# Eight depths by 8192 pixels per MLP chunk, a 2048-column first activation and a third shared bank

**Profiler page.** The page is one execution under the profiler, slowest core; times in us unless marked ns, Lnnn a source line. Parts: engine busy times, 40 slices in busy tenths (PEclk is TensorE's granted clock), DMA queues, the critical chain, the costliest instruction groups (busy, mean ns, idle before and its releaser), DMA issues. The chain is left out here.

```text
span 9326.0 us, 448546 instructions
## 1 busy us (share of the span) xinstructions
PE 8848.9 (95%) x199690; PEld 3696.6 (40%) x199690; DVE 8762.5 (94%) x9984; ACT 8085.3 (87%) x12777; POOL 5789.8 (62%) x2583
## 2 busy tenths in 40 slices
PE   7999999999999999999999999899999999999999
PEld 4555555555555555555555555311111111111111
DVE  6999999999999999999999999899999999999998
ACT  6888888888887888888888888699999999999999
POOL 6999999999999999999999999400000000000000
PEclk9999999999999999999999999899999999999999
DMA  4333333333333333333333333211111111111110
GB/s 116 98 94 90 85 82 87 99 99 95 85 83 83 96 94 96 86 88 77 87 88 83 87 84 82 58 32 32 34 34 32 32 31 32 34 32 32 34 34 19
DMA packets 394249, 638.98 MB, mean 69 GB/s; under 512 B 98016, under 2 KB 98626, under 8 KB 391810
## 3 DMA queue, kind: packets, MB, share of 16 engines
q1 hardware_dynamic: 389184, 608.56, 25.1%
q10 hardware_dynamic: 2498, 0.95, 0.0%
q0 software_dynamic: 640, 0.77, 0.0%
HBM read 270.15 MB, written 71.30 MB: 37 GB/s over the span
## 5 line engine op out<-in xcount | busy, mean ns | idle before, releaser
L1087 DVE TENSOR_TENSOR_SCAN arena<-arena,carried,ps 128x512 f32<-128x512 f32 x3968 | 4758.3, 1260 | 284.9 <-PE ps L505 271.4
L934 POOL TENSOR_TENSOR arena<-arena 128x1024 f32<-128x1024 f32 x2048 | 4799.9, 2394 | 89.8 <-PE ps L516 35.4
L1152 DVE SCALAR_TENSOR_TENSOR arena<-arena,neg_p 128x512 f32<-128x512 f32 x4096 | 2748.1, 744 | 0.1
L804 ACT ACTIVATE arena<-arena,a_neg 128x512 f32<-128x512 f32 x4096 | 2662.3, 710 | 15.7 <-DVE arena L1087 8.9
L505 PE MATMUL ps<-arena 64*32 64x128 f32 x131072 | 2306.2, 275 | 71.9 <-DVE arena L1087 41.7
L505 PEld LDWEIGHTS ps<-arena 64*32 64x32 f32 x131072 | 1848.2, 106 | 1197.1 <-DVE arena L1087 666.4
L873 ACT ACTIVATE arena<-ps,b2t 128x1024 f32<-128x1024 f32 (+1 forms) x2048 | 2076.2, 1077 | 201.1 <-PE ps L637 193.7
L637 PE MATMUL ps<-arena,w2s 32*32 32x512 f32 x32768 | 1549.3, 600 | 115.2 <-ACT arena L873 102.9
L879 ACT ACTIVATE arena<-ps,bm 128x1024 f32<-128x1024 f32 x1024 | 1165.6, 1138 | 2.0 <-PE ps L648 2.0
L648 PE MATMUL ps<-arena,m 64*32 64x512 f32 x16384 | 1127.4, 600 | 3.3 <-ACT arena L879 0.9
L516 PE MATMUL ps<-arena,sel 128*32 128x512 f32 x8192 | 1012.1, 611 | 66.5 <-POOL arena L934 60.9
(11 more groups left out here) (138 smaller groups left out, 5738.2 us busy)
## 6 DMA issues: line engine op xcount, KB each, us to landing
arena<-arena SPq DMA_DIRECT2D x4096, 64.0 KB, 2.4
arena<-c_d SPq DMA_DIRECT2D x1024, 128.0 KB, 3.3
xr<-in_x SPq DMA_DIRECT2D x128, 256.0 KB, 3.2
x_d<-xr SPq DMA_DIRECT2D x128, 256.0 KB, 3.3
xs<-x_d SPq DMA_DIRECT2D x128, 256.0 KB, 4.2
xr<-x_d SPq DMA_DIRECT2D x128, 256.0 KB, 3.7
out<-arena SPq DMA_DIRECT2D x128, 256.0 KB, 2.4
xs<-in_x SPq DMA_DIRECT2D x96, 256.0 KB, 3.2
```

The lines of the kernel that those rows point to most:

```text
L804: A(dA[(UNITS * t + m) % DR][:, gi, :], drep[:, e, :], ACT.Exp, scale=a_neg[:, e, 2 * gp + gi:2 * gp + gi + 1]).then_inc(s_dA, 1)
L934: nc.gpsimd.tensor_tensor(hc[m % CR], H[:, m % HR, :, :], crep[:, 2 * gp:2 * gp + 2, :], ALU.mult).then_inc(s_ch, 1)
L1087: V.tensor_tensor_scan(H[:, m % HR, gi, :], dA[(UNITS * t + m) % DR][:, gi, :], dbu[m % 2].rearrange("p (l g) -> p g l", g=2)[:, gi, :], 0 ...
L1152: m = V.scalar_tensor_tensor(out=t1[k % 4][:, q, :], in0=g[par], scalar=neg_p[:, i:i + 1], in1=gs_[par], op0=ALU.max, op1=ALU.add)
```

**Starting point.**

- measured time, median of 3 runs: 9322.48 us (9307.45 to 9324.88)
- span of the profiled execution: 9326.0 us
- window of 3300 us in the MLP stage (6000 to 9300), busy: TensorE / VectorE / ScalarE: 3188.18 / 3148.14 / 3110.72 us
- granted TensorE clock in that window; in 5700 to 6000: 1.00; 0.91 of full speed
- `mm2` in that window: 32320 matmuls, 1525.1 us busy
- `mm3` in that window: 16160 matmuls, 1112.0 us busy
- `mm4` in that window: 4040 matmuls, 538.8 us busy
- `leaky2` of ScalarE, 1024 columns: 1767 instructions, 1901.5 us busy
- `leaky2` of ScalarE, 512 columns: 253 instructions, 185.0 us busy
- `leaky2` of VectorE, second instruction (L1163): 253 instructions, 692 ns each

**Reference program.**

```python
f = _lrelu(_conv1x1(x, sw1, sb1))            # 128 -> 64
f = _lrelu(_conv1x1(f, sw2, sb2))            # 64 -> 32
f = _conv1x1(f, sw3, sb3)                    # 32 -> 16 features of a pixel
pts = linspace(-1, 1, 128)                   # depth points
h = _lrelu(_conv1x1([f, pts], mw1, mb1))     # 17 -> 32, for each pixel and depth
h = _lrelu(_conv1x1(h, mw2, mb2))            # 32 -> 32
h = _lrelu(_conv1x1(h, mw3, mb3))            # 32 -> 16
sdf = sigmoid(_conv1x1(h, mw4, mb4))         # 16 -> 1
x = x + sdf
```

**Change tried.** A chunk is now 8 depth points x 8192 pixels. A group k is one depth point for four feature tiles (2048 columns side by side), so one scalar per partition serves all, and `leaky1` becomes one instruction. Four feature tiles serve 16 chunks; the first four are made before the first chunk, later ones as before, one in four chunks, four tiles ahead. `SHARED` gets a third group. `mm4` combines four groups' third activations (eight buffers `t3` instead of four) and runs in groups 5 and 7, and in groups 1 and 2 of the next chunk, instead of groups 3, 5, 7 and 1; the sigmoid of a chunk moves from group 2 to group 3 of the next chunk.

```diff
-SHARED = (1, 3)
+DEPTHS = P // NG
+SHARED = (1, 3, 5)
...
 # TensorE, layer1
-                    if k in (3, 5, 7):
-                        mm4(t, (k - 3) // 2)
-                    if k == 1 and not first:
-                        mm4(t - 1, NG // 2 - 1)
+                    if k in (5, 7):
+                        mm4(t, (k - 5) // 2)
+                    if k in (1, 2) and not first:
+                        mm4(t - 1, k + 1)
...
 # TensorE, before the first chunk (ScalarE and VectorE likewise)
-            first_layer(1, 0)
-            first_layer(1, 1)
-            second_layer(1)
-            third_layer(1)
+            for f in range(1, GQ + 1):
+                first_layer(f, 0)
+                first_layer(f, 1)
+                second_layer(f)
+                third_layer(f)
...
 # ScalarE
-                act.wait_ge(s_m4, t * (NG // 2) + (k // 2 - 1))
-                A(t3[k % 4], m3_ps, ACT.Prelu, bias=bm3[:, :], alpha=SLOPE).then_inc(s_t3, 1)
+                act.wait_ge(s_m4, (t - 1) * (NG // 2) + 2 * (k // 4) + 2)
+                A(t3[k], m3_ps, ACT.Prelu, bias=bm3[:, :], alpha=SLOPE).then_inc(s_t3, 1)
...
-                    if k == 2 and not first:
+                    if k == 3 and not first:
                         sdf(t - 1)
...
 # VectorE
-                for q in range(GQ):
-                    i = GQ * (NG * (n % 4) + k) + q
-                    m = V.scalar_tensor_tensor(out=t1[k % 4][:, q, :], in0=g[par], scalar=neg_p[:, i:i + 1], in1=gs_[par],
-                                               op0=ALU.max, op1=ALU.add)
-                m.then_inc(s_l1, 1)
+                i = point(n, k)
+                V.scalar_tensor_tensor(out=t1[k % 4].rearrange("p q l -> p (q l)"), in0=g[s % 2], scalar=neg_p[:, i:i + 1], in1=gs_[s % 2],
+                                       op0=ALU.max, op1=ALU.add).then_inc(s_l1, 1)
```

More of the change, by code:

```diff
@@ L37, in mamba_sdf_kernel @@
                      mw3_bd, mb3, mw4_bd, mb4, center, group_mean, ones_mean, ident, select, diagonal, pad_mask,
-                     points, points_t, same_group, out):
+                     points, same_group, out):
     B, _, N = x.shape
@@ L90, in mamba_sdf_kernel @@
         pts = sb("pts", [P, P])
-        pts_t = sb("pts_t", [P, NG * GQ])
         neg_p = sb("neg_p", [P, P])
-        b2t = sb("b2t", [P, NG * GQ])
+        b2t = sb("b2t", [P, P])
         gw = sb("gw", [P, P])
@@ L153, in mamba_sdf_kernel @@
         t2 = [over(16 + 4 * i, 4).rearrange("p (k l) -> p k l", k=GQ) for i in range(4)]
[L154 to L160, removed]
+        t3 = [over(32 + 2 * i, 2).rearrange("p (k l) -> p k l", k=2) for i in range(8)]
+        g = [over(48 + 4 * i, 4) for i in range(2)]
+        gs_ = [over(56 + 4 * i, 4) for i in range(2)]
+        f1 = [over(64 + i, 1) for i in range(2)]
+        f2 = over(66, 1)
+        sg = over(67, 1)
+        ob = [over(68 + i, 1) for i in range(2)]
         ps = ctx.enter_context(nc.psum_tensor("ps", [P, 8, L], F32))
@@ L221, in mamba_sdf_kernel @@
             (m1[:], mw1_t), (m1p[:], mw1_pt), (bm1[:], mb1), (m2[:], mw2_bd), (w2s[:], mw2_rt), (bm2[:], mb2), (m3[:], mw3_bd),
-            (bm3[:], mb3), (m4[:], mw4_bd), (bm4[:], mb4), (pts[:], points), (pts_t[:], points_t), (gmask[:], same_group),
+            (bm3[:], mb3), (m4[:], mw4_bd), (bm4[:], mb4), (pts[:], points), (gmask[:], same_group),
         ]
@@ L242, in wide, with feature_tile, point @@
         def wide(v, n):
[L244 to L249, removed]
+            b, i, depth = n // T, n % T // DEPTHS, n % DEPTHS
+            return v[b, NG * depth:NG * depth + NG, :].rearrange("d (j s) -> (d j) s", j=4 * GQ)[:, i * L:(i + 1) * L]
+        def feature_tile(f, j):
+            return xs[j], 16 * ((B - 1) * T // SR + f)
+        def point(n, k):
+            return NG * (n % DEPTHS) + k
         def extra(b, i):
@@ L342, in load_x1, with load_features @@
                 sp.dma_start(xr[place], wide(x1_d, n)).then_inc(s_x[place], 16)
[L344 to L347, removed]
+            def load_features(f, pair):
+                if f > 1:
+                    sp.wait_ge(s_f1, 2 * (f - 1) + pair + 1)
+                b, i, q = (f - 1) // (T // 4), (f - 1) % (T // 4) // GQ, (f - 1) % GQ
                 for j in (2 * pair, 2 * pair + 1):
-                    first = j * (N // 4) + i * L
+                    first = (4 * q + j) * (N // (4 * GQ)) + i * L
                     sp.dma_start(xs[j], x1_d[b, :, first:first + L]).then_inc(s_xs[j], 16)
@@ L354, in layer1 @@
                     load_x1(n + 4)
-                if n % 4 in (1, 2) and n // 4 + 3 <= NT // 4:
-                    load_features(n // 4 + 3, n % 4 - 1)
+                if n % 4 in (1, 2) and n // 4 + GQ + 2 <= NT // 4:
+                    load_features(n // 4 + GQ + 2, n % 4 - 1)
                 sp.wait_ge(s_ob, n + 2)
@@ L374, in _ @@
                 load_x1(n)
-            for pair in range(2):
-                load_features(2, pair)
+            for f in range(2, GQ + 2):
+                for pair in range(2):
+                    load_features(f, pair)
             for n in range(NT):
@@ L392, in _ @@
             pe.wait_ge(s_pt, 1)
-            mm(ps[:, 2, 0:NG * GQ], m2[:, :], pts_t[:, :], start=True, stop=True).then_inc(s_pe0, 1)
+            mm(ps[:, 2, 0:P], m2[:, :], pts[:, :], start=True, stop=True).then_inc(s_pe0, 1)
             pe.wait_ge(s_dve0, 3)
@@ L603, in first_body, with first_layer, second_layer @@
                         conv(t + 2, 1, h, a)
-            def first_layer(s, pair):
+            def first_layer(f, pair):
                 for j in (2 * pair, 2 * pair + 1):
-                    tile, loaded = feature_tile(s, j)
+                    tile, loaded = feature_tile(f, j)
                     pe.wait_ge(s_xs[j], loaded)
                 if pair == 0:
-                    pe.wait_ge(s_g, s)
+                    pe.wait_ge(s_g, f)
                 else:
-                    pe.wait_ge(s_f1l, 2 * s + 1)
+                    pe.wait_ge(s_f1l, 2 * f + 1)
                 for a in range(2):
-                    tile, _ = feature_tile(s, 2 * pair + a)
-                    m = mm(f_ps[64 * a:64 * a + 64], s1r[:, (s - 1) // (T // 4), :], tile, start=True, stop=True)
+                    tile, _ = feature_tile(f, 2 * pair + a)
+                    m = mm(f_ps[64 * a:64 * a + 64], s1r[:, (f - 1) // (T // 4), :], tile, start=True, stop=True)
                 m.then_inc(s_f1, 1)
-            def second_layer(s):
-                pe.wait_ge(s_f1l, 2 * s + 2)
+            def second_layer(f):
+                pe.wait_ge(s_f1l, 2 * f + 2)
                 for a in range(2):
@@ L622, in second_layer, with third_layer @@
                 m.then_inc(s_f2, 1)
-            def third_layer(s):
-                pe.wait_ge(s_f2l, s + 1)
+            def third_layer(f):
+                pe.wait_ge(s_f2l, f + 1)
                 mm(f_ps, gw[:, :], f2, start=True, stop=True).then_inc(s_gp, 1)
@@ L652, in mm4 @@
             def mm4(t, v):
-                pe.wait_ge(s_t3, t * NG + (2 * v + 2))
+                pe.wait_ge(s_t3, t * NG + 4 * (v // 2) + 4)
                 if v == 0:
@@ L658, in mm4 @@
                     m = mm(m4_ps[32 * quadrant:32 * quadrant + 32, :], m4[:, v, :],
-                           t3[(2 * v + quadrant // 2) % 4][:, quadrant % 2, :], start=v == 0, stop=v == NG // 2 - 1)
+                           t3[4 * (v // 2) + quadrant][:, v % 2, :], start=v == 0, stop=v == NG // 2 - 1)
                 m.then_inc(s_m4, 1)
             def layer1(n):
-                t, first, ahead = n + 1, n == 0, n // 4 + 1 < NT // 4
-                s, depth = n // 4 + 2, n % 4
+                t, first, ahead = n + 1, n == 0, n // 4 + GQ < NT // 4
+                f, part = n // 4 + GQ + 1, n % 4
                 for k in range(NG):
@@ L670, in layer1 @@
                         mm3(t - 1, NG - 1)
-                    if k in (3, 5, 7):
-                        mm4(t, (k - 3) // 2)
-                    if k == 1 and not first:
-                        mm4(t - 1, NG // 2 - 1)
+                    if k in (5, 7):
+                        mm4(t, (k - 5) // 2)
+                    if k in (1, 2) and not first:
+                        mm4(t - 1, k + 1)
                     if ahead:
[L676 to L681, removed]
+                        if k == 0 and part < 2:
+                            first_layer(f, part)
+                        if k == 0 and part == 2:
+                            second_layer(f)
+                        if k == 4 and part == 2:
+                            third_layer(f)
             group_mean(0, pp[:, 0, 0:1])
@@ L698, in _ @@
             mm3(NT, NG - 1)
-            mm4(NT, NG // 2 - 1)
+            for v in (2, 3):
+                mm4(NT, v)
         @block.scalar
@@ L855, in first_body, with first_layer, second_layer @@
                 diagonals(t + 1)
[L857 to L860, removed]
+            def first_layer(f, pair):
```

(62 more changed lines are left out.)

**Estimate beforehand.** The prediction took a loop of TensorE and ScalarE in the MLP stage to set the pace. Loop gain and start cost summed to -46 + 36 = -10 us, giving 9312 us, expected between 9258 and 9352 us.

**Outcome.** Run time stayed within half a per cent, down by 0.29%.

The kernel takes 9294.0 us (median of 7 runs, 9285.8 to 9302.51) against 9324.08 us (7 runs, 9307.45 to 9325.16) for the kernel before. The ratio is 0.9971, 95% interval 0.996 to 0.9982: faster by 0.29%, 30 us. The profiled executions have spans of 9297.9 and 9326.0 us, 28.1 us apart.

A forecast was written before the change was run, and what follows sets the result against it.

The forecast's parts named there:

- The loop of TensorE and ScalarE sets the pace: MLP stage: matmuls and evictions waiting on each other set the order, 6.48 us for two groups, 25.9 us for eight.
- one of the four layer-4 blocks leave this loop: MLP stage: with layer 4 in groups 5, 7, 1, 2, groups 3 and 4 have none; ScalarE with its sigmoid binds there.
- VectorE's gain is one that nothing waits for: First activation: one wide instruction saves 3.3 us per chunk, the third bank adds 1.4; VectorE's net 1.9 us shortens nothing.
- The third bank takes 0.43 us from ScalarE: Group 5 of each chunk: the third shared bank takes 0.43 us from ScalarE, counted as a gain on the loop.
- Four feature tiles at the start cost 36 us: Start of the MLP stage: four tiles instead of one before the first chunk, 12 us a tile, 36 us more, almost none regained.
- A gain of 0.36 us a chunk, 46 us in all: MLP loop: stepping through eight groups gives about 25.8 us a chunk, 0.36 us less, 46 us over 128 chunks.
- The way to slower: Groups 1 and 2: neighbouring layer-4 blocks make ScalarE wait, the loop wins nothing, 9358 us; slower overall had chance 0.18.

**Why the prediction was right in its direction, and short in its size.**

The forecast was 9312 us, the measured time is 9294.0. The range, 9258 to 9352 us, held the kernel before as well, and a change within 0.2% was thought likelier (0.45) than a faster kernel (0.37); the gain is 0.29%.

**The main cause.** The kernel is faster because layer 4 and the sigmoid stand in other groups of the loop. The kernel before with nothing but this order took 9268.37 us against 9323.67 (ratio 0.9938, 0.9923 to 0.9954). With the wide first activation and the three shared banks kept, but layer 4 in every second group again, the changed kernel took 9332.31 us (ratio 1.0009). The wide instruction, the third bank and the new chunk shape leave the loop as it is: with the order in place, a chunk without feature work takes 25.62 to 25.64 us with them or without.

**The loop of TensorE and ScalarE sets the pace: right.** Before, two groups took 6.48 us: the layer-2 matmuls of an even group, their eviction by ScalarE, the second half of the odd group's layer-2 matmuls that waits for it, layer 3, layer 4. The prediction had one of the four layer-4 blocks leave this loop, with ScalarE binding instead. That is so, for a reason that it did not spell out. Each pair of an even and an odd group still holds one block; what changed is that one block stands in an even group. In an odd group its 1.0 us adds to the pair. In an even group TensorE waits for ScalarE anyway: before, layer 2 of the odd group started 2.45 us after the pair's start, with 0.24 us of idle time, and took 2.00 us because its second half waited another 0.73 us for ScalarE. The block in group 2 fills this wait (first the weight load of that second half, kernel before; then the kernel after, pair from 7524.69):

```profile
7518.92 0.18 PEld L637 LDWEIGHTS ps<-arena,w2s 32*32 32x32 f32 x16 [0.73 <-ACT arena L873]
```

```profile
7526.85 1.06 PE L663 MATMUL ps<-arena,m 128*32 128x512 f32 x8
7527.85 1.29 PE L642 MATMUL ps<-arena,w2s 32*32 32x512 f32 x32
...
7529.15 1.09 PE L653 MATMUL ps<-arena,m 64*32 64x512 f32 x16
...
7530.73 1.58 PE L642 MATMUL ps<-arena,w2s 32*32 32x512 f32 x32 [0.49 <-ACT arena L880]
```

Layer 2 of group 3 now starts 3.16 us after the pair's start and takes 1.29 us: it ends at 4.45 us, as before. No block follows it; TensorE waits 0.49 us for ScalarE's eviction, and the next even group starts at 6.04 us. The pairs of a chunk take 6.49, 6.04, 6.62 and 6.48 us, 0.3 us less than four times 6.48. The feature matmuls of the kernel before show the same wait being filled: with 1.08 us of them in an even group, from 7543.63, that pair too took 6.49 us (7541.48 to 7547.97).

**VectorE's gain is one that nothing waits for: right.** With four instructions of 512 columns and two shared banks put back into the changed kernel, VectorE was busy for 3094.11 of 3200 us instead of 2901.62, and the kernel took 9300.18 us instead of 9294.0; the intervals of the two ratios, 0.9966 to 0.9984 and 0.996 to 0.9982, overlap almost wholly. The Trainium skill, on the page "VectorE: DVE Perf Modes" (section "The TRN2 errata"), says that VectorE pays a fixed extra latency per instruction, so that one large tile pays it once and many small ones each time; this case's trace agrees, 2.30 us for 2048 columns against four times 0.671, and shows as well that the saving is worth nothing off the path.

**The third bank takes 0.43 us from ScalarE, and ScalarE's work in group 5 is on the loop: wrong.** With two shared banks put back alone the kernel took 9298.04 us (ratio 0.9972 against 0.9971). ScalarE waits for layer 2 after group 5 either way, 0.34 us with two banks and 0.77 with three: without the third bank it works 0.43 us more in a chunk and waits 0.44 us less.

**Four feature tiles at the start cost 36 us: right.** The first eviction of the first chunk came 54.59 us after the group norm instead of 18.98, 35.6 us later. This is why the changed kernel keeps only part of the 55 us that the order brings. In the profiled executions it is 31.6 us longer than the kernel with the order alone (9297.9 against 9266.3): 35.7 lost at the start, 0.4 won before it, and 3.7 won from the first eviction on. The medians are 25.6 us apart; the profiled execution of the changed kernel lies 5.7 us above its median.

**A gain of 0.36 us a chunk, 46 us in all: too small; this is the term that was mis-sized.** The stage from its first eviction won 61.1 us. The mean chunk fell from 26.13 to 25.67 us, by 0.46; the prediction had about 25.8. Chunks without feature work fell from 25.93 to 25.62, so 0.31 is the loop itself; the remaining 0.15 is what the feature work no longer costs, 0.05 us a chunk on average instead of 0.20. The prediction names no change in what the feature work costs. Its working is not of one piece either: 25.8 us is 0.36 below the mean chunk of 26.2, but only 0.1 below the 25.9 of the four pairs whose durations it stepped through, and it counts on the third bank, which brought nothing. That 46 came as near to 61 as it did is in part luck. The trace of the kernel before shows the place, in a chunk with a first feature layer (ScalarE: eviction of group 1, third activation, sigmoid, eviction of group 2; then TensorE, group 3), and after it the last two in a chunk without features:

```profile
7546.25 1.71 ACT L873 ACTIVATE arena<-ps,b2t 128x1024 f32<-128x1024 f32 x2
...
7547.82 1.15 ACT L879 ACTIVATE arena<-ps,bm 128x1024 f32<-128x1024 f32 x1
...
7548.81 0.73 ACT L884 ACTIVATE arena<-ps,bm 128x512 f32<-128x512 f32 x1
...
7549.38 2.17 ACT L873 ACTIVATE arena<-ps,b2t 128x1024 f32<-128x1024 f32 x2
...
7550.69 2.01 PE L637 MATMUL ps<-arena,w2s 32*32 32x512 f32 x32 [0.49 <-ACT arena L873]
```

```profile
7523.23 2.12 ACT L873 ACTIVATE arena<-ps,b2t 128x1024 f32<-128x1024 f32 x2 [0.19 <-PE ps L637]
...
7524.49 2.00 PE L637 MATMUL ps<-arena,w2s 32*32 32x512 f32 x32 [0.21 <-ACT arena L873]
```

As the rows suggest, a feature eviction in group 0 and the sigmoid in group 2 push ScalarE's next eviction past the point where its matmuls are done: it starts without waiting, 1.41 us after the matmuls at 7547.97, where a chunk without features has 1.19 (from the matmuls at 7522.04), and TensorE waits 0.49 us for it instead of 0.21; that pair took 6.75 us (7547.97 to 7554.72) instead of 6.48. With the sigmoid two groups later (layer 4 in every second group, group 4 for the sigmoid) every chunk took 25.93 us, with feature work or without. That the sigmoid's place alone does this was not run; it was moved together with layer 4 in all kernels. Outside the mean chunk, the last interval between sigmoids is 3.4 us shorter after (20.28 instead of 23.64), since the sigmoid stands one group later in all chunks but the last, and the stretch from the first eviction to the first sigmoid 1.4 us longer; the 2.6 us before the stage were not forecast either, and nothing in the change explains them; in the six profiled executions of all kernels the norm's last ScalarE instruction starts anywhere from 5946.25 to 5952.51 us.

**The way to slower, two neighbouring layer-4 blocks that make ScalarE wait until nothing is won:** it did not come. ScalarE's wait for layer 2 was 57.3 us of 1000 after and 54.4 before, and the 38 us that the kernel lost with the blocks apart again (9332.31 against 9294.0) show the opposite sign.

**Busy shares and the path.** On the page "Perfetto Trace Analysis" (section "Identifying the Most-Contended Engine") the Trainium skill says that TensorE's busy share is not a good measure of how close it is to its limit. The trace agrees: in 3200 us of the stage TensorE was busy for 3092.85 us before and 3099.38 after, while a chunk became 0.46 us shorter.

**What to carry to other kernels.**

Where several engines are all near 95% busy, find the loop of waits that repeats and put each instruction of it into a sum; work taken from an engine beside that loop only turned into waiting here, even 3 us of every 26. Look in that loop for the place where an engine waits anyway, and put work there: layer 4's blocks, moved one or two groups later so that one of them fills such a wait, with the sigmoid behind them, won 55 us without any work removed. Count what a larger unit of work costs once, at its start, before the loop can begin; here it gave back 36 us.

**What had not been expected.**

The four feature tiles at the start run at half of TensorE's clock. The windows view of the kernel after (busy TensorE, weight loads, VectorE, ScalarE, GpSimd; granted clock, DMA share, GB/s):

```profile
5940.00:5950.00 10.00, 4.75 (x12) 1.97 (x8) 4.33 (x8) 0.37 (x2) 0.00 (x0) 0.67 0.11 35
5950.00:5960.00 10.00, 6.30 (x16) 1.25 (x16) 0.94 (x6) 1.48 (x3) 0.00 (x0) 0.50 0.88 286
...
5980.00:5990.00 10.00, 6.96 (x14) 1.12 (x10) 1.29 (x2) 1.37 (x2) 0.00 (x0) 0.50 0.28 93
...
6010.00:6020.00 10.00, 9.64 (x176) 2.06 (x176) 9.97 (x7) 9.84 (x11) 0.00 (x0) 1.00 0.01 2
```

From 5950 to 6000 us the granted clock is 0.50, the lower of its two levels, 1.2 GHz. In the 10 us before, with TensorE busy for 4.75 us, it was 0.67; in these 50 us TensorE was busy for 6.1 to 7.0 us of each 10, one short step at a time. The single tile of the kernel before meets the same: 0.50 from 5960 to 5970 us. In the dense chunks it is at 1.00 again. The feature matmuls pay for it: the last step of a tile, two records of 512 columns, took 2.07 us there and 1.13 us inside the loop at the full clock.

```profile
5996.52 2.07 PE L631 MATMUL ps<-arena,gw 128*128 128x512 f32 x2 [0.79 <-ACT arena L873]
...
7507.52 1.13 PE L631 MATMUL ps<-arena,gw 128*128 128x512 f32 x2
```

With four steps in a tile, this difference taken for each, and three tiles more than before, an estimate from these two rows is 3 x 4 x 0.94 = 11 of the 36 us.
